# The last piece of x ahead of Wdu's ninth chunk, one store ahead of the last chunk, batches 1 and 2 stored by three quarters and one quarter of D

**Profile.** How to read it: one execution, slowest core, us unless ns; L and a number is a source line. 1 busy time by engine, 2 the same in 40 slices (tenths; PEclk the granted TensorE clock), 3 DMA queues, 4 the chain that set the end, 5 groups by cost and what they waited for, 6 DMA issues and landing times.

```text
span 207.9 us, 3169 instructions
## 1 busy us (share of the span) xinstructions
PE 174.4 (84%) x1290; PEld 105.6 (51%) x1290; DVE 154.6 (74%) x62; ACT 57.4 (28%) x103; POOL 74.1 (36%) x58
## 2 busy tenths in 40 slices
PE   1044498779797979989899998899999999998992
PEld 0010053424252425858586684567673765668970
DVE  2368997898999999934476495849999999984553
ACT  2000105111111111425254453264442454434000
POOL 2000000000000000445365883576758669698000
PEclk9998869999999999999999999999999999999999
DMA  6999999999999999999999999999999999999987
GB/s 215 426 419 432 419 438 419 432 426 432 426 432 426 432 422 403 418 437 429 418 426 430 433 411 416 440 432 426 429 422 432 419 435 411 405 386 376 362 300 286
DMA packets 15161, 85.12 MB, mean 409 GB/s; under 512 B 1062, under 2 KB 8235, under 8 KB 10284
## 3 DMA queue, kind: packets, MB, share of 16 engines
q1 hardware_dynamic: 15136, 84.94, 99.1%
q10 hardware_dynamic: 12, 0.00, 0.0%
HBM read 76.55 MB, written 8.39 MB: 409 GB/s over the span
## 4 chain that ended last, share of the span: by engine, by line
PE 54%; DMA 31%; DVE 11%; ACT 1%; issue 1%; SPq 0%; DVEq 0%
DMA w<-in_L_cond_Wdd_dram 24%; PE acc L580 18%; PE dn L694 14%; DVE w L336 11%; PE bank L718 10%; PE bank L683 7%; DMA w<-in_L_cond_Wdu_dram 7%; PE gt L594 1%; PE bank L624 1%; PE gt L597 1%; PE gt L610 1%; ACT g_rows L413 1%; ACT down L463 0%; DVE xs L388 0%; ACT xt L455 0%
## 5 line engine op out<-in xcount | busy, mean ns | idle before, releaser
L336 DVE STREAM_TRANSPOSE w<-w 128x4096 f32<-128x4096 f32 (+1 forms) x38 | 142.4, 3763 | 38.2 <-DMA w<-in_L_cond_Wdu_dram 24.7
L580 PE MATMUL acc<-w,st 128*32 128x512 f32 (+1 forms) x608 | 65.6, 559 | 22.8 <-DVE w L336 22.4
L528 POOL TENSOR_TENSOR xs<-xs,bu_all 128x1024 f32<-128x1024 f32 x16 | 37.8, 2368 | 103.0 <-PE bank L683 103.0
L580 PEld LDWEIGHTS acc<-w,st 128*32 128x32 f32 x608 | 16.5, 112 | 57.1 <-issue 33.6
L718 PE MATMUL bank<-wu_b,down 128*128 128x128 f32 (+2 forms) x224 | 32.1, 294 | 1.0 <-issue 0.6
L694 PE MATMUL dn<-xt,wd_b 128*128 128x256 f32 x128 | 30.8, 384 | 1.6 <-ACT down L463 0.9
L718 PEld LDWEIGHTS bank<-wu_b,down 128*128 128x128 f32 x224 | 27.6, 191 | 8.3 <-issue 5.8
L535 POOL TENSOR_TENSOR xs<-up_s,xs 128x512 f32<-128x512 f32 x20 | 25.4, 1283 | 10.2 <-ACT up_s L473 10.2
L694 PEld LDWEIGHTS dn<-xt,wd_b 128*128 128x128 f32 x128 | 23.0, 190 | 5.9 <-issue 2.3
L413 ACT ACTIVATE g_rows<-acc 128x512 f32<-128x512 f32 x16 | 9.6, 598 | 46.9 <-PE acc L580 46.9
L455 ACT ACTIVATE xt<-bank 128x512 f32<-128x512 f32 x32 | 17.3, 596 | 11.6 <-PE bank L683 11.6
(11 more groups left out here) (34 smaller groups left out, 41.0 us busy)
## 6 DMA issues: line engine op xcount, KB each, us to landing
w<-in_L_cond_Wdd_dram SPq DMA_DIRECT2D x15, 2048.0 KB, 13.1
w<-in_L_cond_Wdu_dram SPq DMA_DIRECT2D x15, 2048.0 KB, 20.9
xs<-in_x_dram SPq DMA_DIRECT2D x8, 1024.0 KB, 21.6
out_dram<-xs SPq DMA_DIRECT2D x7, 512.0 KB, 5.5
out_dram<-xs SPq DMA_DIRECT2D x3, 1024.0 KB, 20.0
w<-in_L_cond_Wdd_dram SPq DMA_DIRECT2D x4, 512.0 KB, 13.3
w<-in_L_cond_Wdu_dram SPq DMA_DIRECT2D x4, 512.0 KB, 16.8
out_dram<-xs SPq DMA_DIRECT2D x6, 256.0 KB, 3.0
```

Of the source, the lines that this page charges most:

```text
L336: nc.vector.transpose(part, part).then_inc(w_turned, 1)
L528: nc.gpsimd.tensor_tensor(xs[:, b, i0:i0 + UNIT_I], xs[:, b, i0:i0 + UNIT_I], bu_pair, ALU.add).then_inc(bu_added, 1)
L580: last = nc.tensor.matmul(a[TILE * place:TILE * (place + 1), k0 * SIDE:k1 * SIDE] .rearrange("p (k l) -> p k l", l=SIDE), st[:, r, low * T ...
```

**Starting point.**

| what | value |
|---|---|
| measured time, median of 3 | 209.62 us (209.51 to 209.62) |
| the profiled execution's own time | 209.74 us |
| its span in the profile | 207.9 us |
| bytes moved, mean rate over the span | 85.12 MB, 409 GB/s |
| PE, DVE, POOL, ACT busy share of the span | 84%, 74%, 36%, 28% |
| PE busy in 160 to 170 us, in 190 to 204 us | 10.00 of 10 us, 14.00 of 14 us |
| last four loads of Wdu (512 KB each): issue, median time to landing | 165.49 to 167.25 us, 16.8 us |
| last add on DVE (L388) | starts at 204.21 us, 0.69 us |
| shortest time of a store from issue to landing | 2.6 us |
| granted TensorE clock, 96 to 204 us | 1.00 of full speed |

**Reference program.**

```python
dWd = ((h @ Wdd.T + bdd) * 0.1).reshape(B, 128, 512)   # Wdd: (65536, 128), 33.5 MB
dWu = ((h @ Wdu.T + bdu) * 0.1).reshape(B, 512, 128)   # Wdu: (65536, 128), 33.5 MB
Wd_b, Wu_b = Wd + dWd, Wu + dWu
down = relu(einsum('bld,bnd->bln', x, Wd_b) + bd)
up   = einsum('bln,bdn->bld', down, Wu_b) + bu
return x + up                                          # x and the output: 8.4 MB each
```

**Change tried.** The eighth piece of x is loaded ahead of the ninth chunk of Wdu (t = 8) and no longer ahead of the sixteenth; pieces 5 and 6 each come one chunk earlier. The store of batch 0's first half of D is issued ahead of the last chunk. The unit of up of batch 3, rows 0 to 3, third quarter, becomes one of GpSimd's (21 of them), and down unit 14 is computed at step 20, so that one down unit is left behind the last chunk; the up unit that stood directly behind it is computed before it as well. Batches 1 and 2 are stored as three quarters of D each and then a quarter in two pieces; rows 0 to 3 of batch 3 are stored once over all of D. VectorE's last two adds are split into batch 0 and batches 1 to 3, and the units of batch 0 wait for the first of these alone. Half of the last turn of x stands ahead of the last group's transposes.

```diff
@@ -55,31 +55,31 @@
 EARLY = 3
 UNITS = [(b, i, 4, q * QD, QD) for q in range(2) for b in range(EARLY) for i in range(0, I, 4)]
 UNITS += [(3, i, 2, 0, HALF) for i in range(0, 4, 2)]
-UNITS += [(b, i, 4, 2 * QD, QD) for b in range(EARLY) for i in range(0, I, 4)]
+UNITS += [(b, i, 4, 2 * QD, QD) for b in range(EARLY) for i in range(0, I, 4)] + [(3, 0, 4, 2 * QD, QD)]
 UNITS += [(0, 0, 2, 3 * QD, QD), (0, 2, 2, 3 * QD, QD), (0, 4, 4, 3 * QD, QD)]
 UNITS += [(b, i, 4, 3 * QD, QD) for b in range(1, B - 1) for i in range(0, I, 4)]
-UNITS += [(3, 0, 4, 2 * QD, QD), (3, 0, 4, 3 * QD, QD)] + [(3, i, 1, 0, D) for i in range(4, I)]
+UNITS += [(3, 0, 4, 3 * QD, QD)] + [(3, i, 1, 0, D) for i in range(4, I)]
 UP_UNITS = len(UNITS)
 BANK_COLS = 2 * HALF
-POOL_UNITS = 20
+POOL_UNITS = 21
 UP_RING = 3
 
 
 
-EARLY_TURNS, EARLY_DOWNS = 4, 3
-TURN_AT = {0: 4, 1: 5, 2: 6, 3: 7, 4: 8, 5: 9, 8: 10, 9: 11, 10: 12, 12: 13, 28: 14}
-DOWN_AT = {0: 3, 1: 4, 2: 5, 3: 6, 4: 7, 5: 8, 7: 9, 8: 10, 10: 11, 11: 12, 14: 13}
+EARLY_TURNS, EARLY_DOWNS = 5, 3
+TURN_AT = {0: 5, 1: 6, 3: 7, 4: 8, 5: 9, 6: 10, 7: 11, 10: 12, 11: 13, 19: 14}
+DOWN_AT = {0: 3, 1: 4, 2: 5, 3: 6, 5: 7, 6: 8, 7: 9, 8: 10, 9: 11, 11: 12, 13: 13, 20: 14}
 assert list(TURN_AT.values()) == list(range(EARLY_TURNS, DOWN_UNITS - 1))
-LATE = (DOWN_UNITS - 2, DOWN_UNITS - 1)
-assert list(DOWN_AT.values()) == list(range(EARLY_DOWNS, LATE[0]))
-UP_COUNT = {9: 1, 11: 1, 12: 1, 13: 1, 14: 1, 15: 1, 17: 1, 18: 1, 19: 1, 20: 1, 21: 1, 22: 1, 23: 2,
-            25: 2, 26: 1, 27: 2}
+LATE = DOWN_UNITS - 1
+assert list(DOWN_AT.values()) == list(range(EARLY_DOWNS, LATE))
+UP_COUNT = {9: 1, 11: 1, 12: 1, 13: 1, 14: 1, 15: 1, 16: 1, 17: 1, 18: 1, 19: 1, 21: 2, 22: 1, 23: 1,
+            24: 1, 25: 2, 26: 1, 27: 2, 28: 1}
 UP_AT, UP_BEFORE_LAST = {}, 0
 for _t, _n in UP_COUNT.items():
     UP_AT[_t] = list(range(UP_BEFORE_LAST, UP_BEFORE_LAST + _n))
     UP_BEFORE_LAST += _n
-UP_BEFORE_DOWN = {LATE[0]: POOL_UNITS + 6, LATE[1]: POOL_UNITS + 8}
-assert UP_BEFORE_LAST == POOL_UNITS - 1
+UP_BEFORE_DOWN = POOL_UNITS + 5
+assert UP_BEFORE_LAST == POOL_UNITS
 
 
 BANK_USE = [("x", m) for m in range(2 * EARLY_TURNS)]
@@ -87,17 +87,17 @@
     if _t in TURN_AT:
         BANK_USE += [("x", 2 * TURN_AT[_t]), ("x", 2 * TURN_AT[_t] + 1)]
     BANK_USE += [("up", e) for e in UP_AT.get(_t, ())]
-BANK_USE += [("up", UP_BEFORE_LAST), ("x", 2 * LATE[1]), ("x", 2 * LATE[1] + 1)]
+BANK_USE += [("x", 2 * LATE), ("x", 2 * LATE + 1)]
 BANK_USE += [("up", e) for e in range(POOL_UNITS, UP_UNITS)]
 USE_OF = {use: k for k, use in enumerate(BANK_USE)}
 
-X_LOAD_AT = {0: 1, 2: 2, 4: 3, 6: 4, 10: 5, 12: 6, 30: 7}
-
-
-
-STORES = [(b, slice(0, I), slice(0, HALF)) for b in range(3)] + [(3, slice(0, 4), slice(0, HALF))]
+X_LOAD_AT = {0: 1, 2: 2, 4: 3, 6: 4, 8: 5, 10: 6, 16: 7}
+
+
+
+STORES = [(0, slice(0, I), slice(0, HALF))] + [(b, slice(0, I), slice(0, 3 * QD)) for b in range(1, 3)]
 STORES += [(0, slice(i, i + 2), slice(HALF, D)) for i in range(0, 4, 2)] + [(0, slice(4, I), slice(HALF, D))]
-STORES += [(b, slice(i, i + 4), slice(HALF, D)) for b in range(1, 3) for i in range(0, I, 4)] + [(3, slice(0, 4), slice(HALF, D))]
+STORES += [(b, slice(i, i + 4), slice(3 * QD, D)) for b in range(1, 3) for i in range(0, I, 4)] + [(3, slice(0, 4), slice(0, D))]
 STORES += [(B - 1, slice(i, i + 1), slice(0, D)) for i in range(4, I)]
 
 
@@ -301,14 +301,16 @@
             for t in range(CHUNKS):
                 if 2 * t in X_LOAD_AT:
                     load_x(X_LOAD_AT[2 * t])
+                if t == CHUNKS - 1:
+                    store(*STORES[0])
                 summed = CHUNKS + t - RING_U + 1 if t >= RING_U else CHUNKS + t - RING_D + 1 if t < RING_D else None
                 if t < CHUNKS - 1:
                     load_chunk(wdu_chunks[t], slot_u(t), summed)
                 else:
                     load_last(wdu_chunks[t], slot_u(t), summed, last_loaded_u)
 
-            stores = 0
-            for b, rows, cols in STORES:
+            stores = 1
+            for b, rows, cols in STORES[1:]:
                 store(b, rows, cols)
                 stores += 1
             sp.wait_ge(out_stored, 16 * stores)
@@ -344,14 +346,18 @@
             def add_last_group():
 
                 g, d = 2 * GROUPS - 1, slice(D - D // GROUPS, D)
-                total = wu_b[:, :, d].rearrange("p b (s c) -> p c s b", c=C)
                 base = base_u[:, d].rearrange("p (s c) -> p c s", c=C)
                 parts = gt[:].rearrange("p c (s a b) -> p c s a b", s=SQ, b=B)
                 dve.wait_ge(g_turned, g + 1)
-                nc.vector.tensor_tensor(total, parts[:, :, :, 1], base.unsqueeze(3).to_broadcast([P, C, SQ, B]),
-                                        ALU.add).then_inc(part1_added, 1)
-                dve.wait_ge(part1_added, 1)
-                nc.vector.tensor_tensor(total, parts[:, :, :, 0], total, ALU.add).then_inc(last_added, 1)
+                for n, batches in enumerate((slice(0, 1), slice(1, B))):
+                    count = batches.stop - batches.start
+                    total = wu_b[:, batches, d].rearrange("p b (s c) -> p c s b", c=C)
+                    nc.vector.tensor_tensor(total, parts[:, :, :, 1, batches],
+                                            base.unsqueeze(3).to_broadcast([P, C, SQ, count]), ALU.add
+                                            ).then_inc(part1_added, 1)
+                    dve.wait_ge(part1_added, n + 1)
+                    nc.vector.tensor_tensor(total, parts[:, :, :, 0, batches], total, ALU.add
+                                            ).then_inc(last_added, 1)
 
             def turn(it):
                 for u in range(TURN_CHUNKS):
@@ -481,8 +487,8 @@
             store_group(GROUPS - 3)
             copy_group(GROUPS - 2, (GROUPS - 2) % 2)
             copy_x_unit(0)
+            store_group(GROUPS - 2)
             copy_x_unit(1)
-            store_group(GROUPS - 2)
             copy_group(GROUPS - 1, (GROUPS - 1) % 2)
             store_group(GROUPS - 1)
             copy_x_unit(2)
@@ -490,6 +496,7 @@
             copy_down(0)
             copy_x_unit(3)
             copy_down(1)
+            copy_x_unit(4)
             copy_down(2)
             for t in range(STEPS - 2):
                 if t % 4 == 2:
@@ -504,10 +511,8 @@
                 for e in UP_AT.get(t, ()):
                     copy_up(e)
             copy_group(2 * GROUPS - 1, 1)
-            copy_up(UP_BEFORE_LAST)
-            copy_x_unit(LATE[1])
-            for j in LATE:
-                copy_down(j)
+            copy_x_unit(LATE)
+            copy_down(LATE)
 
         @block.gpsimd
         def _(pool):
@@ -556,9 +561,7 @@
                     add_group(t // 4)
                 for e in UP_AT.get(t, ()):
                     finish_unit(e)
-            for e in range(UP_BEFORE_LAST, POOL_UNITS):
-                finish_unit(e)
-            add_bu(LATE[1])
+            add_bu(LATE)
 
         @block.tensor
         def _(pe):
@@ -629,11 +632,11 @@
                     if low == 0 and later(it, 1):
                         pe.wait_ge(g_ready, 2 * it + n - 1)
                     if isinstance(it, int) and c == CHUNKS - 1:
+                        turn_x_unit(1)
                         sum_last(CHUNKS, u, acc[n])
                         continue
                     if isinstance(it, int) and c == CHUNKS - 2:
                         turn_x_unit(0)
-                        turn_x_unit(1)
                         turn_down_group(GROUPS - 2, 0)
                     sum_chunk(c + 1, low, u, acc[n])
                     if u == 3 and is_first(it):
@@ -655,7 +658,7 @@
                             pe.wait_ge(base_d_summed, 1)
                         if not (isinstance(it, int) and it == TURNS - 1):
                             turn_down_group(2 * it, 0)
-                    if not is_first(it) and not (isinstance(it, int) and u == LOWS):
+                    if not is_first(it) and not (isinstance(it, int) and u):
                         keep_busy(1 if u % LOWS == 0 else 2)
 
             def wait_bank(kind, n):
@@ -708,8 +711,8 @@
                 b, rows, cols = unit_at(e)
                 if cols.stop > max([unit_at(before)[2].stop for before in range(e)], default=0):
                     pe.wait_ge(group_added, min(cols.stop * GROUPS // D, GROUPS - 1))
-                    if cols.stop == D:
-                        pe.wait_ge(last_added, 1)
+                if cols.stop == D:
+                    pe.wait_ge(last_added, 1 if b == 0 else 2)
                 if downs_for(e) > max([downs_for(before) for before in range(e)], default=0):
                     pe.wait_ge(down_ready, downs_for(e))
                 wait_bank("up", e)
@@ -727,6 +730,7 @@
             down_unit(0)
             turn_x_unit(3)
             down_unit(1)
+            turn_x_unit(4)
             down_unit(2)
             for t in range(STEPS - 2):
                 g = GROUPS + t // 4
@@ -746,16 +750,13 @@
                     up_unit(e)
 
```

(15 more changed lines are left out.)

**Effect.** About level: a run takes 0.48% more time than it did.

The changed kernel takes 210.48 us (median of 6 runs, 210.33 to 210.55) against 209.60 us of the kernel before on the same chips (209.25 to 209.64): a ratio of 1.0048, 95% interval 1.0037 to 1.0059. It is 0.9 us slower where 1.1 us faster was forecast. The profiled execution took 210.55 us, its span is 208.7 us.

What follows compares the result with a forecast made beforehand. DMA engines and TensorE together were taken to bound the end. With 3.4 us off and 2.3 on, TensorE ends about 1.1 us earlier, DMA allowing nearly the same: 208.5 us, range 207.7 to 209.5.

Steps and rivals of the forecast that it cites:

- that the DMA side would give nearly as much as TensorE: At the kernel's end, the DMA side was said to allow nearly the same as TensorE's gain of about 1.1 us.
- the one hole of about 1 us ahead of the last stores: DMA engines after 201 us: two slices at 6 tenths were said to hold about 1 us of idle time.
- wider rows against narrower ones: Stores: those that become wider should about pay for the ones of a quarter of D.
- that the last sums come later through the store ahead of the last chunk: Ahead of the last chunk: a 1 MB store costs 2.7 to 2.9 us, making TensorE's last sums some 2.3 us later.
- the bytes of x ahead of the last chunk stay the same: Loads: x brings the same bytes ahead of the last chunk, only earlier; only the 1 MB store is added there.
- the delay of the last sums: TensorE's last sums were to end some 2.3 us later, at 189.1 instead of 186.8 us.
- find room between the chunks: Moved TensorE work was to find room earlier, since chunks from the ninth on land about 2.4 us later.
- The forecast's own way to the other side: TensorE full between chunks delays the sums further, or quarter stores drain slowly: either costs 1.5 us more, 210.2 us; slower 0.12.
- From the last sums to the first up unit: TensorE's stretch behind the last sums: was 3.0 us, should leave about 2.2 us.
- from there to the last unit: TensorE's tail: one down unit (1.73 us) and one up unit (0.89 us) are removed behind the last sums.
- rows of 512 bytes would drain slowly: Quarter stores at the end: a feared slow drain of 512-byte rows, costing 1.5 us more and giving 210.2 us.

**Why the prediction was wrong.**

**The cause of the slower time.** TensorE's last up unit did end earlier, by 0.44 us (203.68 for 204.12 us). The time was lost behind it: from the last add to the end of the span it is 4.2 us for 3.0, because 1.12 MB of stores were still to be moved when that add ended, for 0.71 MB before. The lost time comes from stores that were not ready when the DMA engines had room, and these variants of the changed kernel show it. The ratio is to the kernel before beside it on the same chips.

| the changed kernel | measured | ratio | last add to end of span | left at the last add |
|---|---|---|---|---|
| as it is | 210.48 us | 1.0048 | 4.2 us | 1.12 MB |
| rows 0 to 3 of batch 3 in two halves of D, the left one behind batch 2's three quarters | 210.36 us | 1.0052 | 4.2 us | 1.10 MB |
| batch 1's left half stored by itself, issued at 177.65 us | 210.48 us | 1.0042 | 4.3 us | 1.12 MB |
| the whole list of stores of the kernel before | 210.47 us | 1.0064 | 4.3 us | 1.29 MB |
| rows 0 to 3 of batch 3 in two halves, the left one first behind the loads | 209.46 us | 0.9990 | 3.2 us | 0.74 MB |

The last row is as fast as the kernel before (0.9962 to 1.0019), and it differs from the second by the place of one 512 KB store: the order alone is worth 0.9 us. Its last two figures are from an execution in which the DMA engines had got 0.3 MB ahead early; the 209.46 us are the median of eleven executions.

First, the stores of three quarters of D wait for GpSimd's units of the third quarter until 184.94 us, and the one queue takes stores in order, so the DMA engines run short at 185 to 187 us; in the kernel before, halves that had long been ready stood there. Second, the 1 MB store of batch 3's rows 0 to 3 waits for the add that ends at 201.02 us, so half a megabyte that was ready long before is kept for the end. Mend only the first, by batch 1's left half, and the DMA engines wait longer ahead of the merged store: 0.33 of full in the microsecond from 199 us, for 0.71. Mend only the second, and the bytes that did not move at 185 us are still in the queue at the end, and all transfers take 0.5 us more (207.37 for 206.87 us of the 16 engines). The list of stores of the kernel before mends both and opens a third hole, 1.3 us at 192 to 194 us, as the ready halves are out before the late last quarter comes. That it takes both rests on the one kernel of the last row; the left half of batch 1 together with the split of batch 3 was not run.

**The step that failed outright: that the DMA side would give nearly as much as TensorE.** The forecast took the one hole of about 1 us ahead of the last stores, held that it could be closed, and set wider rows against narrower ones. It did not set down for each store when its last unit is ready, in the order of the queue. The widths did cancel: all transfers together took 206.88 us of the 16 engines before and 206.87 after. The time of readiness did not: the hole at 185 us is new, the one ahead of the last stores stayed, and the end of the DMA work came 0.8 us later and not 1.1 us earlier. The profile before could have warned: its transfers took 206.88 of 207.9 us, and the forecast wanted a span of 206.8 us with as many bytes. Packet times overlap a little (shares of 1.03 to 1.10 in full stretches), so that is no strict bound.

**The step that was right in size and wrong in its reason: that the last sums come later through the store ahead of the last chunk.** The last transposes ended at 188.55 us, forecast was 188.4; that they agree is luck. Putting that store behind the last chunk again changed nothing (210.45 us, transposes starting at 179.57 for 179.60 us). It is the last piece of x: loaded earlier alone, in the kernel before, it made the transposes start at 179.59 instead of 177.22 us and cost 2.25 us (211.74 for 209.49 us beside it). Before, this megabyte came between the last two chunks, where VectorE needs 8.95 us for the transposes of both and had the next data in time; now it stands ahead of a chunk for which VectorE waits. The store took the free place, and so costs nothing there. That the bytes of x ahead of the last chunk stay the same was true and beside the point.

**A term too small: the delay of the last sums.** They were put at 189.1 us and ended at 189.96. With the piece of x moved alone they ended at 189.25 us, so the other 0.7 us is the moved work. The forecast let it (one down unit, two up units) find room between the chunks; TensorE was full there, and was still at a moved up unit when the transposes of the last chunk's first quarters were done, so that the last sums began only at 188.03 us. The forecast's own way to the other side named this, at 1.5 us where it was 0.9.

**Terms that held.** From the last sums to the first up unit it took 2.05 us (about 2.2 forecast), from there to the last unit 11.67 us, just the 14.29 us of before less one down and one up unit. The forecast feared that rows of 512 bytes would drain slowly; they did, but with the gain on the wider ones the transfers took no more time in all.

With these terms the sum is +3.10 - 0.92 - 2.62 = -0.44 us for TensorE, and +1.2 us behind it: +0.8 us in the span, +0.88 us measured.

**What to carry to other kernels.**

Where one in-order queue carries the stores, write beside each the time at which its last unit is ready and the bytes issued until then. A wider store is ready only when its last part is. Two separate harms, a queue that runs dry and bytes kept for the end, can each hide the gain of mending the other, so try both together. In this case a load of 1 MB was free where VectorE still had 8.95 us of work, and cost 2.25 us where VectorE waited; ask for the place of a load, and not only for the count of bytes.

**What the runs showed of the hardware that was not expected.**

By the packet records of the changed kernel's trace, rows of 512 bytes moved at 289 GB/s (1.05 MB in 3.64 us of the 16 engines), of 1,024 bytes at 342, of 1,536 at 360, of 2,048 at 383 (all of these are stores), and the 16,384-byte packets of the weight loads at 423. The Trainium skill, DMA: Bandwidth & Descriptors, section Specifications, gives 512 bytes as the least transfer for line rate; the traces of this case do not agree, since stores of 512-byte rows run at 68% of the rate of those loads and at 75% of that of the 2,048-byte stores. The same section gives a fabric ceiling of 435 GB/s; the trace agrees, with the 423 GB/s of the load packets.

Stores of the same 1,024-byte rows moved faster with ready stores in line behind them than after the queue had run dry. With the old list of stores in the changed kernel, the stretch of 186 to 190 us ran at 377 to 387 GB/s, and that of 194 to 200 us, behind the hole, at 313 to 340. By the packets' own times the difference is smaller, 355 for 335 GB/s; the rest is that packets overlap more in the first (DMA share 1.07 for 1.00). Why was not isolated; TensorE and VectorE are busy in both, and each store waits for its adds in the second.
